# Row maxima carried into spare rows of the query stacks by small transfers, in layers three and four, with five stack slots

**Trace summary.** The page is one execution under the profiler, slowest core; times in us unless marked ns, Lnnn a source line. Parts: engine busy times, 40 slices in busy tenths (PEclk is TensorE's granted clock), DMA queues, the critical chain, the costliest instruction groups (busy, mean ns, idle before and its releaser), DMA issues.

```text
span 943.4 us, 23240 instructions
## 1 busy us (share of the span) xinstructions
PE 702.2 (74%) x9148; PEld 551.8 (58%) x9148; DVE 697.9 (74%) x1843; ACT 520.7 (55%) x931; POOL 110.5 (12%) x100
## 2 busy tenths in 40 slices
PE   0135889879999999959988665999987304599971
PEld 0024777646777777748766454888963104378751
DVE  1478877778779898887886874666667998677758
ACT  0321668669999999927645422555444512256540
POOL 3103026500000000014240000000001120000000
PEclk9966999979999999999999786999997756799995
DMA  7052523010000001023320002122210000222201
GB/s 286 17 179 90 148 68 80 14 24 1 2 2 2 24 2 35 2 93 80 97 58 14 17 1 56 46 71 72 54 25 0 0 0 1 56 61 65 48 2 44
DMA packets 90093, 45.68 MB, mean 48 GB/s; under 512 B 73017, under 2 KB 87522, under 8 KB 89602
## 3 DMA queue, kind: packets, MB, share of 16 engines
q1 hardware_dynamic: 88482, 39.27, 15.1%
q0 software_dynamic: 1504, 4.94, 1.4%
HBM read 30.53 MB, written 16.39 MB: 50 GB/s over the span
## 4 chain that ended last, share of the span: by engine, by line
PE 52%; DVE 24%; issue 10%; ACT 5%; SPq 4%; DMA 3%; POOL 1%; DVEq 0%; POOLq 0%; ACTq 0%
PE bank L543 6%; PE bank L676 6%; PE bank L545 6%; PE bank L544 6%; PE bank L602 5%; PE bank L663 5%; PE bank L664 5%; SPq L384 2%; PE bank L711 2%; DVE NM L1349 2%; DMA SQ<-qscr 2%; PE bank L891 2%; PE bank L872 2%; PE bank L601 2%; PE bank L691 1%
## 5 line engine op out<-in xcount | busy, mean ns | idle before, releaser
L1035 ACT ACTIVATE PR<-bank 128x512 f32<-128x512 f32 x256 | 151.4, 592 | 156.4 <-PE bank L664 155.7
L1349 DVE TENSOR_REDUCE NM<-bank 128x4 f32<-128x512 f32 x256 | 173.1, 679 | 53.5 <-PE bank L602 52.4
L663 PE MATMUL bank<-SQ,SK 128*128 128x128 f16 x1024 | 156.2, 223 | 0.4 <-ACT PR L1035 0.4
L664 PE MATMUL bank<-NHL,SELW 128*128 128x128 f16 x1024 | 156.0, 222 | 0.0
L602 PE MATMUL bank<-SK,SQ 128*128 128x128 f16 x1024 | 117.4, 231 | 24.0 <-DMA SQ<-qscr 17.4
L121 DVE SCALAR_TENSOR_TENSOR REGION<-REGION,HS 128x512 f16<-128x512 f32 x144 | 104.2, 762 | 27.8 <-ACT REGION L1064 26.6
L1057 ACT ACTIVATE REGION<-bank,EXPERTS 128x512 f32<-128x512 f32 x144 | 108.3, 779 | 6.1 <-PE bank L545 5.3
L602 PEld LDWEIGHTS bank<-SK,SQ 128*128 128x128 f16 x1024 | 84.3, 105 | 44.8 <-issue 23.0
L663 PEld LDWEIGHTS bank<-SQ,SK 128*128 128x128 f16 x1024 | 102.4, 100 | 2.0 <-ACT PR L1035 1.0
L543 PE MATMUL bank<-REGION 128*128 128x128 f16 x576 | 99.5, 220 | 4.4 <-DVE REGION L121 4.1
L664 PEld LDWEIGHTS bank<-NHL,SELW 128*128 128x128 f16 x1024 | 102.3, 100 | 0.2
(11 more groups left out here) (278 smaller groups left out, 1457.6 us busy)
## 6 DMA issues: line engine op xcount, KB each, us to landing
SK<-kscr SPq DMA_DIRECT2D x64, 128.0 KB, 2.6
SQ<-qscr SPq DMA_DIRECT2D x256, 32.0 KB, 2.2
kscr<-PJH SPq DMA_DIRECT2D x32, 128.0 KB, 2.1
qscr<-PJH SPq DMA_DIRECT2D x32, 128.0 KB, 2.1
REGION<-up_w_in SPq DMA_DIRECT2D x3, 768.0 KB, 4.6
REGION<-down_w_in SPq DMA_DIRECT2D x3, 768.0 KB, 5.9
kscr<-k_const_in POOLq DMA_DIRECT2D x1, 2048.0 KB, 17.6
kscr<-PJL SPq DMA_DIRECT2D x16, 128.0 KB, 2.1
```

The costliest lines, as they stand in the source:

```text
L663: pe.matmul(dst[:, cols], SK[:, slot, cols], SQ[:, slot, j, cols], start=L != 2, stop=False)
L664: mm = pe.matmul(dst[:, cols], SELW[:, NG * j + g, :], NHL[:, b % 2, :], start=False, stop=True)
L1035: act.activation(PR[:, m % 4, :], bank[2 + m % 2][:], ACT.Exp, scale=float(DK) ** -0.5).then_inc(exp_done, 1)
L1349: dve.tensor_reduce(NM[:, b % 2, 4 * j:4 * j + 4], bank[n % 2][:].rearrange("p (g t) -> p g t", g=NG), AX.X, ALU.max, negate=True).then_in ...
```

**Timings so far.**

| what | before |
|---|---|
| time, median of 3 runs | 943.02 us (942.72 to 943.04) |
| the profiled execution | 945.32 us, its span 943.4 us, mean granted TensorE clock 0.899 |
| TensorE, VectorE, ScalarE, GpSimd busy | 702.2, 697.9, 520.7, 110.5 us |
| TensorE's share of the chain that ended last | 52%, VectorE's 24% |
| L1349, VectorE's row maxima of one unit | 256 of them, mean 679 ns |
| L1035, ScalarE's exponential of one unit | 256 of them, mean 592 ns |
| L664, the product with `NHL` and `SELW` | 1024 of them; 60 in 860 to 880 us |
| load of one batch's `SK`, of one unit's `SQ` | 2.6 us, 2.2 us from issue to landing |

**Task.**

```python
# layer three (mask of its own for every batch and token); layer four is alike,
# with the keys and values from ctx_1024 and a mask per key
query = (layernorm(x) @ Wq.T).reshape(B, S, H, dk).transpose(0, 2, 1, 3)
key_  = (ctx @ Wk.T)...;  value = (ctx @ Wv.T)...
scores = einsum('bhqd,bhkd->bhqk', query, key_) / sqrt(dk)
scores = where(mask == 0, -1e9, scores)
attn = softmax(scores, axis=-1)
x = x + tanh(g) * (einsum('bhqk,bhkd->bhqd', attn, value)... @ Wo.T)
```

**Change tried.** In layers three and four (`NEAR`) the maxima go into rows 7 and 11 of each 32-row group of `SQ`, by four GpSimd transfers per batch; the same rows of the keys in `kscr` hold the constant 32768, so the score product subtracts the maximum itself and the product with `SELW` is not issued. The shifted scores and all that follows come four steps later (`wait`), and all layers have five stack slots.

```diff
+SLOTS = 5
+NEAR = (2, 3)
+def later(L):
+    return 4 if L in NEAR else 0
...
-        SK = sb("SK", [P, 4, CT], F16)
-        SQ = sb("SQ", [P, 4, 4, CT], F16)
+        SK = sb("SK", [P, SLOTS, CT], F16)
+        SQ = sb("SQ", [P, SLOTS, 4, CT], F16)
...
# sync: loads of the stacks
-                    sp.wait_ge(st_done, units0 + 4 * (b - BC + 1))
+                    if b >= SLOTS:
+                        sp.wait_ge(st_done, units0 + 4 * (b - SLOTS + 1))
...
# gpsimd
+            for row in (7, 11):
+                dst = kscr[NEAR[0] * NC:(NEAR[-1] + 1) * NC].rearrange("c (j r) t -> r (c j) t", r=32)[row]
+                pool.dma_start(dst, a["q_const"][0:1, :].to_broadcast((4 * NC * len(NEAR), NG * CT))).then_inc(big_rows, 16)
...
+            def maxima_rows(L):
+                for b in range(NB):
+                    seen = NB * L + b
+                    pool.wait_ge(nm_lo, seen + 1)
+                    for j in range(4):
+                        if b >= 2:
+                            pool.wait_ge(st_done, UNITS * L + 4 * (b - 2) + j + 1)
+                        pool.dma_start(SQ[32 * j + 7:32 * j + 12:4, b % SLOTS, j, :], NMR[8 * j:8 * (j + 1), b % 4, :]
+                                       ).then_inc(max_in[j][b % 2], 16)
+            maxima_rows(2)
             for i in range(5):
...
+            maxima_rows(3)
...
# tensor
-                    if j == 0:
+                    if L in NEAR:
+                        pe.wait_ge(max_in[j][b % 2], 16 * (NB // 2 * NEAR.index(L) + b // 2 + 1))
+                    elif j == 0:
                         pe.wait_ge(nm_lo, batches0 + b + 1)
...
-                        pe.matmul(dst[:, cols], SK[:, slot, cols], SQ[:, slot, j, cols], start=L != 2, stop=False)
-                        mm = pe.matmul(dst[:, cols], SELW[:, NG * j + g, :],
-                                       NHL[:, b % 2, :], start=False, stop=True)
+                        mm = pe.matmul(dst[:, cols], SK[:, slot, cols], SQ[:, slot, j, cols], start=L != 2, stop=L in NEAR)
+                        if L not in NEAR:
+                            mm = pe.matmul(dst[:, cols], SELW[:, NG * j + g, :],
+                                           NHL[:, b % 2, :], start=False, stop=True)
...
-                for n in range(STEPS):
+                for n in range(STEPS + wait):
                     if n < UNITS and not (L == 1 and n < 2):
                         scores(L, n)
-                    if 0 <= n - ST_LAG < UNITS:
-                        shifted(n - ST_LAG)
+                    if 0 <= n - ST_LAG - wait < UNITS:
+                        shifted(n - ST_LAG - wait)
...
# scalar: high half, of 32 rows (each maximum stands twice)
+                            act.activation(NMZ[:, b % 4, :], bank[7][0:2 * NH, 0:P], ACT.Identity,
+                                           scale=LOWC[:, 0:1]).then_inc(nm_hi, 1)
...
# vector
+                if L in NEAR and j == 3:
+                    order(ins)
+                    both = NM2[:, b % 2, :].rearrange("p (j r g) -> p j r g", j=4, r=2)
+                    ins = dve.tensor_copy(both[:, :, 1, :], both[:, :, 0, :])
+                ins.then_inc(max_done, 1)
...
+                            low(dve, NMR[:, b % 4, :], bank[7][0:2 * NH, 0:P], 1.0 / BIG, NMZ[:, b % 4, :]).then_inc(nm_lo, 1)
...
-                    if L == 3 and n == 11:
+                    if L == 3 and n == 4:
                         inverse_root(MV, slice(2 * BC, NB))
```

More of the change, by code:

```diff
@@ L127, in due, with stacked @@
     return b if off == 0 and 0 <= b < NB else None
+SLOTS = 5
+NEAR = (2, 3)
+def later(L):
+    return 4 if L in NEAR else 0
+def stacked(L, b):
+    slot = b % SLOTS
+    per_layer = len(range(slot, NB, SLOTS))
+    return 80 * (L * per_layer + b // SLOTS + 1)
 def earlier(L):
@@ L172, in flamingo @@
         VA = VAF[:, 0:VA_N].rearrange("p (b h d) -> p b h d", b=NB, h=VL * NH)
-        SK = sb("SK", [P, 4, CT], F16)
-        SQ = sb("SQ", [P, 4, 4, CT], F16)
+        SK = sb("SK", [P, SLOTS, CT], F16)
+        SQ = sb("SQ", [P, SLOTS, 4, CT], F16)
+        NMR = sb("NMR", [2 * NH, 4, P], F16)
+        LOWC = sb("LOWC", [2 * NH, 1])
+        NMZ = sb("NMZ", [2 * NH, 4, P], F16)
         XN = SQ[:].rearrange("p s j t -> p (s j t)").bitcast(F32)[:, 0:NB * P].rearrange("p (b d) -> p b d", b=NB)
@@ L196, in flamingo @@
         NM = sb("NM", [P, 2, NH])
+        NM2 = sb("NM2", [P, 2, 2 * NH])
         NHL = sb("NHL", [P, 2, P], F16)
@@ L302, in flamingo @@
         v_mm, v_out, v_ones = sem("v_mm"), sem("v_out"), sem("v_ones")
-        xn_ready, xt_mm, xt_hi, xt_lo = (sems(n, 9) for n in ("xn_ready", "xt_mm", "xt_hi", "xt_lo"))
-        stack_in, zeroed = sems("stack_in", 4), sem("zeroed")
+        xn_ready = sems("xn_ready", 9)
+        xt_mm, xt_hi, xt_lo = ({i: sem(f"{n}{i}") for i in used} for n, used in (
+            ("xt_mm", (0, 1, 2, 4, 5, 6, 7, 8)), ("xt_hi", (0, 1, 2, 4, 6, 7)), ("xt_lo", (0, 1, 2, 4, 5, 6, 8))))
+        stack_in, zeroed = sems("stack_in", SLOTS), sem("zeroed")
+        low_rows, big_rows = sem("low_rows"), sem("big_rows")
+        max_in = [sems(f"max_in{j}_", 2) for j in range(4)]
         s_done, max_done, nt_done, nm_hi, nm_lo = (
@@ L378, in load @@
                 k, q = (src.rearrange("p (g t) -> p g t", g=NG)[:, :, cols] for src in (kscr[L * NC + c], qscr[c]))
+                slot = b % SLOTS
                 if "k" in sides:
-                    sp.dma_start(SK[:, i, :].rearrange("p (g t) -> p g t", g=NG), k).then_inc(stack_in[i], 16)
+                    sp.dma_start(SK[:, slot, :].rearrange("p (g t) -> p g t", g=NG), k).then_inc(stack_in[slot], 16)
                 if "q" in sides:
@@ L383, in load @@
                         rows = slice(32 * j, 32 * (j + 1))
-                        sp.dma_start(SQ[rows, i, j, :].rearrange("p (g t) -> p g t", g=NG), q[rows]).then_inc(stack_in[i], 16)
+                        sp.dma_start(SQ[rows, slot, j, :].rearrange("p (g t) -> p g t", g=NG), q[rows]
+                                     ).then_inc(stack_in[slot], 16)
             for L in range(NL):
@@ L389, in _ @@
                     sp.wait_ge(mask_rows, 16 * 2 * NC)
+                    sp.wait_ge(big_rows, 32)
                 if L > 0:
@@ L590, in scores @@
                 b, j = divmod(n, 4)
-                slot = b % 4
+                slot = b % SLOTS
                 dst = bank[n % 2]
                 if j == 0:
-                    pe.wait_ge(stack_in[slot], 20 * batches0 + 80 * (b // 4 + 1))
+                    pe.wait_ge(stack_in[slot], stacked(L, b))
                 if n >= 2:
@@ L630, in attention @@
                 units0, batches0 = earlier(L)
+                wait = later(L)
                 if L == 2:
@@ L678, in values @@
                     mm.then_inc(pv_done, 1)
-                for n in range(STEPS):
+                for n in range(STEPS + wait):
                     if n < UNITS and not (L == 1 and n < 2):
                         scores(L, n)
-                    if 0 <= n - ST_LAG < UNITS:
-                        shifted(n - ST_LAG)
+                    if 0 <= n - ST_LAG - wait < UNITS:
+                        shifted(n - ST_LAG - wait)
                     if n == PV_LAG:
                         pe.wait_ge(v_out, NB * min(L + 2, NL))
-                    b = due(n, Y_LAG)
+                    b = due(n - wait, Y_LAG)
                     if b is not None:
@@ L692, in attention @@
                                   ).then_inc(y_done, 1)
[L693 to L696, removed]
+                    m = n - PV_LAG - wait
+                    if 0 <= m < UNITS and m % 2 == 1:
+                        values(m - 1)
+                        values(m)
+                    b = due(n - wait, T_LAG)
                     if b is not None:
@@ L715, in attention @@
                         pe.wait_ge(max_done, units0 + b * 4 + 4)
[L716 to L719, removed]
+                        if b >= 4 + wait // 4:
+                            pe.wait_ge(x_done, batches0 + b - 3 - wait // 4)
+                        if L in NEAR:
+                            pe.transpose(bank[7][0:2 * NH, 0:P], NM2[:, b % 2, :], ID[:]).then_inc(nt_done, 1)
+                        else:
+                            pe.transpose(bank[7][0:NH, 0:P], NM[:, b % 2, :], ID[:]).then_inc(nt_done, 1)
+                    b = due(n - wait, OT_LAG)
                     if b is not None:
                         pe.wait_ge(on_done, batches0 + b + 1)
-                        pe.wait_ge(nm_lo, batches0 + min(b + 4, NB))
+                        pe.wait_ge(nm_lo, batches0 + min(b + 4 + wait // 4, NB))
                         if b >= 1:
@@ L733, in attention @@
                     if c is not None:
-                        if n > T_LAG:
-                            pe.wait_ge(on_done, batches0 + (n - T_LAG) // 4 + 1)
+                        if n > T_LAG + wait:
+                            pe.wait_ge(on_done, batches0 + (n - T_LAG - wait) // 4 + 1)
```

(57 more changed lines are left out.)

**Forecast.** TensorE was taken to set the pace in layers three and four. Gains of 14 and 11 us less 5.5 for the longer pipeline made 19.5, from 943.0 to about 923.5; predicted 924 us, 8 in 10 between 915 and 937.

**Effect.** The edit saved 0.6% of the run time.

The changed kernel takes 938.49 us (median of 8 runs, 934.40 to 942.48) beside 942.87 us for the kernel before (8 runs, 939.51 to 946.89): a ratio of 0.994, interval 0.9914 to 0.9965. Beside further runs of the kernel before it stood at 0.9925 (0.9897 to 0.9953). So it is faster, by 4 to 7 us, 0.6 to 0.75% by the ratios. The profiled execution took 942.48 us, its span 940.6 us: it is the slowest of its eight, so the traces show a smaller difference (2.8 us) than the medians.

A forecast was written before the change was run, and what follows sets the result against it.

The forecast's parts named there:

- the removed product: Layers three and four: sixteen SELW products fewer per batch, about 0.9 us each batch; 14 us gained in the third, 11 in the fourth.
- the longer pipeline: Start and end of both layers, pipeline four units longer: 2.5 us charged to the third layer, 3 us to the fourth.
- the product paced the third layer: Third layer, TensorE busy 20.00 of 20.00 us: nearly all of about 14 us should be gained.
- the fourth layer would keep 0.7 of the 0.9 us: Fourth layer: TensorE 4.1 and VectorE about 4.0 us per batch would not fully overlap; about 11 us gained.
- the clock is full: Steady stretches of layers three and four: TensorE's clock is already full, so fewer products mean less time.
- the transfers would be hidden: Four GpSimd transfers per batch, 2.3 us of at least 4.5; maxima ready over 5 us before use, so no cost.
- the strongest way to end slower: GpSimd transfers at 1.6 us instead of 0.58, 6.4 us per batch pacing both layers, ending near 955 us; slower overall 0.10.
- layers one and two would hardly move: Layers one and two, given a fifth slot: hardly any change in time; no term in the sum.

**Why the direction was right and the size wrong.**

The forecast was 924 us: 25 us from the removed product, less 5.5 us for the longer pipeline (all that follows the scores comes four units later), 19.5 us gained. 4 to 7 us came. The main cause is that the longer pipeline was charged too little. Removing the product by itself, in the old pipeline, was worth 20.6 us (ratio 0.9782); the longer pipeline with its fifth slot cost 9.4 us with the product put back (ratio 1.0099), and about 13 us beside the kernel without the product (0.9916 with the longer pipeline and nothing transferred, 0.9782 with the old). So about half of the gain, or more, was lost with it. The second cause is in the fourth layer, where half of the freed TensorE time became waits that had been short or hidden; it is already contained in the 20.6.

- That the product paced the third layer was right. The step said 0.9 us of each batch, 14 us in the layer; the batch fell from 7.15 to 6.36 us, 0.79, which is 12.6 us in sixteen.
- That the fourth layer would keep 0.7 of the 0.9 us failed. It kept 0.45 (5.56 to 5.11 us), 7 us in sixteen batches instead of 11. The step saw VectorE's load as the second limit (3.7 us of a batch of 5.3, then 4.0; the 5.3 was counted in one stretch of 20 us, over nine batches it is 5.56). Not load but order was it. TensorE's transpose of the heads' output waits for the split maxima, which ScalarE starts only after an exponential and a 0.58 us copy. This wait was 0.32 us a batch before. Four products of 0.055 us fewer ahead of it (0.22) and a high half of 0.35 us instead of 0.26 make 0.63 us, which is what the trace shows batch after batch. With the product left out and nothing else changed, 0.32 and 0.22 make 0.54, and 0.54 was measured. The kernel has this wait because the transpose writes the bank (`bank[7]`) that the split reads. The Trainium skill, "PSUM — Partial Sum Buffer", section "PSUM bank collisions raise a hardware error", asks for guards by bank and quadrant and not by address. No run here tried without it.
- The second limit there is the loading of the stacks. SyncE issues five loads a batch, about 0.6 us each, and only after the batch's place is free; in the batch shown the last one then took 3.39 us until the scores ran. Before, such a load stood on the chain of waits too, but TensorE did not wait for one in 855 to 885 us; in the changed kernel it waits 0.9 us there. Both the old and the new pipeline leave five steps for this, and the steps had become shorter. A fifth slot did not help, since the longer pipeline holds each slot four units longer. With the loads issued unit by unit the changed kernel took 933.29 us (0.9858 of the kernel before, against 0.9925 without) and the batch 4.94 us; with the copy also moved behind the maxima 925.85 us (0.9797) and 4.55 us. That this is near the forecast for the change itself does not bear the forecast out: two more edits stand in it.
- The longer pipeline was charged 5.5 us and cost 9.4 (ratio 1.0099 with the product put back and nothing sent). The step charged a start at the pace of the row maxima and an end at that of the exponentials. The trace of that kernel shows the ends: 25.6 instead of 20.7 us from the fourteenth batch's maxima to the last exponential of the third layer, 20.0 instead of 16.2 in the fourth. In the fourth the start is longer too: 8.4 us instead of 6.0 until the first maxima are split, as the inverse roots of 2.4 us on VectorE now stand ahead of them. Part of this comes back in the first batches, presumably because fewer stages run beside them (18.7 instead of 22.3 us for four batches of the fourth layer). Together the two attentions lose 4.7 us in that trace, which is of its fastest execution, and the stretch between them 1.8; where the rest of the 9.4 us lies is open. No run separates the lag from the fifth slot and the earlier inverse roots.
- The start of the fourth layer lasts longer at TensorE's lower clock too, which the forecast left out when it said that the clock is full. Busy time in three stretches of 4 us, the granted clock in the third column from the end, first before and then after:

```profile
824.00:828.00 4.00, 4.00 (x36) 3.93 (x34) 2.54 (x7) 1.92 (x4) 0.00 (x0) 0.50 0.07 16
828.00:832.00 4.00, 4.00 (x75) 3.20 (x74) 3.22 (x13) 1.89 (x4) 0.00 (x0) 0.95 0.14 33
832.00:836.00 4.00, 3.42 (x53) 2.59 (x52) 3.83 (x10) 3.49 (x7) 0.00 (x0) 1.00 0.17 37
```

```profile
824.00:828.00 4.00, 2.68 (x16) 1.80 (x17) 3.97 (x12) 0.36 (x1) 2.38 (x4) 0.50 0.35 76
828.00:832.00 4.00, 3.25 (x28) 2.68 (x27) 2.84 (x7) 2.47 (x3) 2.17 (x4) 0.50 0.03 4
832.00:836.00 4.00, 3.88 (x45) 2.46 (x43) 2.43 (x5) 3.20 (x6) 1.97 (x4) 0.77 0.02 2
```

  0.50 is 1.2 GHz. The attention began 1.5 us earlier in the changed kernel, yet the clock rose about 5 us later, after a start in which TensorE had less to do. The sum also had no term for the stretch between the two attentions. There the same products of TensorE took 49.8 instead of 45.4 us at a mean granted clock of 0.68 instead of 0.73, and the stretch lasted 3.7 us longer than the 115.1 before (118.8 us and 118.5 in two traces; 115.7 to 118.8 in the other kernels with the longer pipeline, 116.6 with the product left out of the old one). Over whole executions beside each other the mean granted clock was 0.878 to 0.890 with the change and 0.889 to 0.906 before. That the clock is what the longer pipeline loses outside the attentions is argued from these rows; what it cost by itself no run separates.
- That the transfers would be hidden was right as far as the runs can tell. Four issues took 4 x 0.548 = 2.2 us of GpSimd a batch, and the kernel without them but with the same pipeline and no product stood at 0.9916, against 0.9925. The 1.6 us per transfer, the strongest way to end slower, did not occur. The Trainium skill, "DMA: Bandwidth & Descriptors", section "Anatomy of one DMA — SWDGE (gpsimd) path", gives a GpSimd transfer a fixed cost of about 2.0 us that does not grow with its size; the trace agrees, with 1.9 us from issue to landing for 2 KB.
- That layers one and two would hardly move was right for their attentions: from 116.5 and 112.1 us to 117.0 and 113.0 from first maxima to last exponential. The third layer began at 581.4 us (582.2 in a second trace) instead of 578.8; with 577.0 and 578.8 us in the two kernels with four slots and 578.1 to 582.2 in those with five, no cost of the fifth slot can be told from the spread.

**What to carry to other kernels.**

When work is taken from a full engine, look at each wait that it has in the period and ask what the work stood in front of: here a wait of 0.32 us behind the removed work grew to 0.54 us when 0.22 us of work ahead of it went, though no engine's load said so. A load that is issued when a slot comes free has a lead counted in steps, so it shrinks with the step; issue it as each part comes free. And a stage that needs a longer lag pays at the start and end of every pass; measure the lag alone, with the old work left in, before charging it, and look at the granted clock in the stretches around it.

**What was not expected of the hardware.**

SyncE's back-to-back issues of stack loads of 32 KB took 0.60 us each in the median (0.56 to 1.74), so five of them are about 3 us until the last is issued, more than the median 2.2 us that a single one takes to land; GpSimd's issues of 2 KB were no dearer, 0.548 us each.
